# A new order of all steps in a two-layer attention and feed-forward kernel

## The edit

The string ORDER is replaced by another order of the same steps; every function stays as it is. The tables of PSUM banks that are worked out from the order follow it. Core of the diff, the beginning of the list and its end (nearly every line of the list differs):

```diff
-ORDER = """
-ld_pack keys_out warm.0 warm.1 warm.2 warm.3 warm.4 keys stats.A.0 aggr.A.0 values_out warm.5 rstd.A.0 rstd.A.1 rstd.A.2
-normed.A.0 stats.A.1 fuse.0.0 ld_k0 values aggr.A.1 normed.A.1 stats.A.2 heads_k scores_max.0 fuse.0.1 ld_w.0.0 xT.A.0
-scores_out.0 heads_v scores.0 xT.A.1 fuse.0.2 scores.1 heads_k_out ld_v0 aggr.A.2 rstd.B.0 fuse.0.3 xT_out.A.0 probsT.0
-softmax_sum.0 xT.A.2 xT.Z.0 normed.A.2 ld_q0 scores.2 attend.0 softmax_rec.0 softmax_out.0 bias xT_out.A.1 scores_max.1
-scores_out.1 rstd.A.3 softmax.0 fuse.1.0 heads_v_out csplit.0 softmax_sum.1 xT_out.A.2 rstd.B.1 wqo_lo fuse.1.1 rstd.C.0
...
-mix.1.0 hidden_out.5.1 hidden_out.6.0 w2.3 mix.1.1 mix.2.0 hidden.5.0 mix.2.1 mix.3.0 own_sumT_out mix.3.1 mix.4.0 hidden.5.1
-hidden.6.0 mix.4.1 mix.5.0 mix.5.1 hidden_out.6.1 mix.6.0 hidden_out.7.0 hidden.6.1 hidden.7.0 own_sumT hidden_out.7.1
-mix_out.0 hidden.7.1 mix.6.1 own_sum ld_w.3.0 mix.7.0 mix.7.1 mix_out.1 project.0 mix_out.2 project.1 mix_out.3 project.2
-ld_slotT finish project.3 ld_slot
+ORDER = """warm.0 warm.5 ld_k0 keys_out warm.3 warm.2 keys stats.A.0 aggr.A.0 normed.A.0 warm.1 fuse.0.0 values warm.4 xT.A.0 values_out
+ld_pack rstd.A.0 heads_k stats.A.1 aggr.A.1 scores_max.0 fuse.0.1 ld_w.0.0 normed.A.1 stats.A.2 scores.0 scores_out.0 bias
+aggr.A.2 rstd.A.1 heads_v rstd.A.2 softmax_sum.0 ld_x.0 normed.A.2 xT_out.A.0 xT.A.1 ld_b2 fuse.0.2 scores.1 fuse.0.3 probsT.0
+softmax_rec.0 scores_max.1 xT.A.2 softmax_out.0 heads_k_out xT.Z.0 l1_keys xT_out.A.1 attend.0 softmax.0 scores_out.1 rstd.B.0
+fuse.1.0 heads_v_out softmax_sum.1 softmax.1 probsT_out.0 rstd.A.3 rstd.B.1 scores.2 fuse.1.1 csplit.0 attend_out.0 fuse.1.2
+softmax_rec.1 rstd.C.0 probsT.1 wqo_lo xT_out.A.2 xT.A.3 stats.B.0 xT.B.0 attend.1 aggr.B.0 xT_out.Z.0 stats.A.3 aggr.A.3
...
+w2.2 mix.3.0 own_sumT mix.4.0 spread_out.1 hidden_out.3.0 hidden_out.3.1 hidden_out.4.0 mix.1.1 own_split.1 S_out.3
+hidden_out.4.1 hidden.5.0 hidden_out.5.0 own_sumT_out hidden_out.5.1 hidden_out.6.0 w2.3 mix.2.1 mix.3.1 ld_w.3.1 hidden.5.1
+hidden_out.6.1 hidden.6.0 hidden.6.1 hidden_out.7.0 mix.4.1 mix.5.0 hidden.7.0 mix.6.0 hidden_out.7.1 hidden.7.1 mix_out.0
+mix.5.1 mix.7.0 mix.6.1 project.0 mix_out.1 mix.7.1 ld_slotT mix_out.2 project.1 mix_out.3 project.2 finish project.3
```

More of the change, by code:

```diff
@@ L80 @@
-hidden.4.0 hidden_out.3.1 S_out.3 spread_out.1 hidden_out.4.0 hidden_out.4.1 hidden.4.1 own_split.1 hidden_out.5.0 mix.0.1
-mix.1.0 hidden_out.5.1 hidden_out.6.0 w2.3 mix.1.1 mix.2.0 hidden.5.0 mix.2.1 mix.3.0 own_sumT_out mix.3.1 mix.4.0 hidden.5.1
-hidden.6.0 mix.4.1 mix.5.0 mix.5.1 hidden_out.6.1 mix.6.0 hidden_out.7.0 hidden.6.1 hidden.7.0 own_sumT hidden_out.7.1
-mix_out.0 hidden.7.1 mix.6.1 own_sum ld_w.3.0 mix.7.0 mix.7.1 mix_out.1 project.0 mix_out.2 project.1 mix_out.3 project.2
-ld_slotT finish project.3 ld_slot
+ORDER = """warm.0 warm.5 ld_k0 keys_out warm.3 warm.2 keys stats.A.0 aggr.A.0 normed.A.0 warm.1 fuse.0.0 values warm.4 xT.A.0 values_out
@@ new lines @@
+softmax_rec.1 rstd.C.0 probsT.1 wqo_lo xT_out.A.2 xT.A.3 stats.B.0 xT.B.0 attend.1 aggr.B.0 xT_out.Z.0 stats.A.3 aggr.A.3
+fuse.1.3 ld_v0 ld_q0 ffn.0 xT.Z.1 softmax_out.1 xT.Z.2 fuse.2.0 probsT_out.1 normed.A.3 normed.B.0 scores.3 scores_max.2
+scores_out.2 probsT.2 fuse.2.1 xT.B.1 attend.2 softmax.2 softmax_sum.2 fuse.2.2 ffn.1 fuse.2.3 rstd.C.1 softmax_rec.2
+xT_out.B.0 xT_out.A.3 probsT.3 attend_out.1 csplit.1 ld_w.0.1 stats.B.1 l1_values ffn_out.0 xT_out.Z.1 aggr.B.1 xT.C.0
+softmax_out.2 xT_out.Z.2 rstd.B.2 normed.B.1 scores_max.3 probsT_out.2 l1_keys_out attend.3 ld_x.1 scores_out.3 stats.C.0
@@ new lines @@
+fuse.3.0 aggr.C.0 xT_out.B.1 softmax.3 softmax_sum.3 xT.C.1 ld_o0 rstd.B.3 attend_out.2 rstd.C.2 wqo normed.C.0 stats.B.2
+softmax_rec.3 softmax_out.3 ffn_out.1 stats.C.1 rstd.C.3 query.0 fuse.3.1 csplit.2 xT.B.2 fuse.3.2 se_scale probsT_out.3
+aggr.C.1 ffn.2 aggr.B.2 sig.0.0 query.1 sig.0.1 xT_out.C.0 normed.C.1 se_out.0 rstd.D.0 attend_out.3 fuse.3.3 stats.B.3
+se_out.1 xT.C.2 normed.B.2 aggr.B.3 query_out.0 val.0.0 ld_x.2 val.0.1 ld_w.0.2 xT_out.C.1 squares.0 xT_out.B.2 l1_values_out
+xT.Z.3 ffn_out.2 sig.1.0 stats.C.2 ld_w.0.3 sig_out.0.1 ld_bo aggr.C.2 xT.B.3 ld_kv1 proj.0 sig_out.0.0 ld_w.1.0 sig_out.0.3
@@ new lines @@
+ld_w.1.1 rstd.D.1 normed.B.3 ffn.3 sig.1.1 query.2 sig_out.0.2 normed.C.2 query_out.1 squares.1 val.1.0 val.1.1 sig.2.0
+xT_out.C.2 xT.C.3 val_out.0.1 se_out.2 proj.1 sig.2.1 se_out.3 query.3 xT_out.Z.3 sig_out.1.0 val.2.0 proj_out.0 val.2.1
+stats.D.0 xT_out.B.3 csplit.3 xT.D.0 ffn_out.3 aggr.D.0 sig_out.1.1 sig_out.1.3 stats.C.3 aggr.C.3 sig_out.1.2 query_out.2
+sig.3.0 proj.2 normed.C.3 val_out.1.1 proj_out.1 sig_out.2.1 stats.D.1 sig_out.2.0 normed.D.0 xT_out.C.3 sig_out.2.3
+sig_out.2.2 aggr.D.1 ld_w.1.2 ld_x.3 sig.3.1 query_out.3 L_part.0.0 ld_w.1.3 L_part.1.0 val_out.2.1 normed_out.D.0 ld_w.2.0
@@ new lines @@
+xT_out.D.0 sig_out.3.0 sig_out.3.1 normed_out.D.1 sig_out.3.2 normed.D.1 sig_out.3.3 proj_out.2 rstd.D.2 stats.D.2 val.3.0
+val_out.3.1 aggr.D.2 normed.D.2 val.3.1 xT_out.D.1 xT.D.1 proj.3 proj_out.3 stats.D.3 normed_out.D.2 L_part.2.0 rstd.D.3 xT.D.2
+aggr.D.3 L_part.0.1 L_part.1.1 xT_out.D.2 ld_w.2.1 normed_out.D.3 L_part.1.2 fill.1 ld_w.2.3 ld_w.3.2 normed.D.3 xT_out.D.3
+L_out.0 L_out.1 xT.D.3 L_out.2 L_part.2.1 L_part.0.2 own_top.1 fill.0 L_part.0.3 own_top.2 L_part.2.2 w2.0 L_part.1.3 T_out.0
@@ new lines @@
+T_out.1 L_part.2.3 own_sum L_out.3 L.3 w2.1 ld_w.2.2 T.0 L_out.4 T.1 T_out.2 L_out.5 L.4 T.2 T_out.3 L.5 T_out.4 w1.0 L_out.6
+S.0 T.3 T.4 L.6 T.5 S_out.0 ld_w.3.0 own_top.3 own_top.4 S.1 L.7 own_top.5 T_out.5 S_out.1 w1.2 w1.3 w1.1 S.2 hidden.0.0
+own_top.6 L_out.7 own_top.7 S_out.2 T.6 own_topT hidden.0.1 own_topT_out slot_rec T.7 T_out.6 hidden.1.0 hidden_out.0.0
+hidden.1.1 hidden_out.0.1 hidden.2.0 ld_w.3.3 ld_slot hidden.2.1 hidden.3.0 spread hidden_out.1.0 T_out.7 hidden_out.1.1 S.3
+hidden.3.1 mix.0.0 mix.1.0 mix.0.1 ld_qo hidden_out.2.0 hidden_out.2.1 hidden.4.0 spread_out.0 own_split.0 hidden.4.1 mix.2.0
```

## The program it belongs to

```python
x = x + xattn0(layernorm(x), ctx + positions)   # 8 heads, in 4 windows, softmax, bias bo
x = x + ffn0(layernorm(x))                      # 8 groups of 256 tokens: (xg @ W1.T + b1) @ W2.T + b2, nothing between
x = x + xattn1(layernorm(x), ctx)               # 16 heads, sigmoid in place of softmax
xn = rms_norm(layernorm(x)); se = rms_norm(slot_embeds)
logits = xn @ se.T                              # 1024 tokens x 1024 slots
slots = xn.T @ softmax(logits, over expert axis)
out = x + softmax(logits, over all slots) @ (gelu(slots @ w1) @ w2)
```

## The kernel as it stood

| what | value |
|---|---|
| time, median of 3 runs | 213.01 us (212.59 to 213.66) |
| the profiled execution: its span, first to last instruction of the slowest core | 211.6 us |
| spans of the 8 cores in it | 209.0 to 211.6 us |
| granted TensorE clock, every core | 1.000 |
| TensorE busy | 203.6 us (96%), 1540 matmuls |
| VectorE busy | 118.0 us (56%) |
| ScalarE busy | 93.3 us (44%) |
| GpSimd busy | 37.0 us (18%) |
| DMA | 17.78 MB, nearly all before 50 us |
| chain that ended last | TensorE 81%, DMA 8%, SyncE issuing 4%, VectorE 3% |

### Its profile

One profiled execution on the slowest core, in us unless ns is written; L12 is line 12 of the kernel. 1 busy time (PEld: TensorE's weight loads), 2 busy tenths in 40 slices (PEclk: granted clock), 3 DMA queues, 4 the chain that ended last, 5 costly groups with the idle time before them and its releaser, 6 DMA issues.

```text
span 211.6 us, 3842 instructions; the slowest of 8 cores (209.0 to 211.6 us)
## 1 busy us (share of the span) xinstructions
PE 203.6 (96%) x1540; PEld 180.7 (85%) x1540; DVE 118.0 (56%) x261; ACT 93.3 (44%) x163; POOL 37.0 (18%) x52
## 2 busy tenths in 40 slices
PE   8999969999999999998999999999999999999994
PEld 8996858888888878766988899999889999999894
DVE  0025488278785777557555745864497456240651
ACT  3003130223474664568317597444666674130340
POOL 5003103010622412133600204000000000019000
PEclk9999999999999999999999999999999999999999
DMA  6899899996000001400320000000000000000001
GB/s 166 288 320 250 245 349 337 342 339 245 0 3 2 0 3 26 173 3 0 110 91 0 0 3 0 0 3 0 0 0 5 0 0 3 0 2 0 3 0 50
DMA packets 4917, 17.78 MB, mean 84 GB/s; under 512 B 546, under 2 KB 930, under 8 KB 4388
## 3 DMA queue, kind: packets, MB, share of 16 engines
q1 hardware_dynamic: 4900, 17.54, 25.3%
HBM read 17.28 MB, written 0.26 MB: 83 GB/s over the span
## 4 chain that ended last, share of the span: by engine, by line
PE 81%; DMA 8%; SPq 4%; DVE 3%; ACT 2%; issue 1%; POOL 1%; DVEq 0%; ACTq 0%
PE psum L291 17%; PE psum L293 17%; PE psum L292 17%; PE psum L1033 10%; DMA bo_s<-in_bo 8%; PE psum L1095 4%; PE psum L1169 3%; PE psum L897 3%; PE psum L911 2%; PE psum L1022 2%; SPq L329 1%; PE psum L1124 1%; PE psum L1003 1%; SPq L332 1%; PE psum L1075 1%
## 5 line engine op out<-in xcount | busy, mean ns | idle before, releaser
L1033 PE MATMUL psum<-w12r 128*128 128x256 f32 x128 | 30.0, 381 | 0.0
L1033 PEld LDWEIGHTS psum<-w12r 128*128 128x128 f32 x128 | 23.5, 190 | 3.0
L576 ACT ACTIVATE hf<-psum,small 128x512 f32<-128x512 f32 x16 | 10.8, 688 | 22.7 <-PE psum L293 21.2
L291 PE MATMUL psum<-e_lo,xn_hi 128*128 128x256 f32 x64 | 18.3, 285 | 0.0
L291 PE MATMUL psum<-e2T_lo,h_hi 128*128 128x256 f32 x64 | 18.2, 284 | 0.0
L621 DVE BATCH_NORM_STATS2 small<-xs 128x6 f32<-128x256 f32 x32 | 11.9, 413 | 11.3 <-DMA xs<-in_x 11.0
L293 PE MATMUL psum<-e2T_hi,h_hi 128*128 128x256 f32 x64 | 18.1, 283 | 0.0
L292 PE MATMUL psum<-e2T_hi,h_lo 128*128 128x256 f32 x64 | 18.1, 283 | 0.0
L293 PE MATMUL psum<-e_hi,xn_hi 128*128 128x256 f32 x64 | 18.1, 283 | 0.0
L292 PE MATMUL psum<-e_hi,xn_lo 128*128 128x256 f32 x64 | 18.1, 283 | 0.0
L427 POOL TENSOR_TENSOR w_lo<-w_f,w_hi 128x512 fp32r<-128x512 f32 x4 | 5.5, 1397 | 68.8 <-ACT w_hi L448 68.8
(11 more groups left out here) (197 smaller groups left out, 518.2 us busy)
## 6 DMA issues: line engine op xcount, KB each, us to landing
w12r<-in_fw SPq DMA_DIRECT2D x16, 512.0 KB, 16.7
w_f<-in_w SPq DMA_DIRECT2D x2, 1024.0 KB, 5.3
xs<-in_x SPq DMA_DIRECT2D x4, 256.0 KB, 12.0
se_f<-in_slotT SPq DMA_DIRECT2D x1, 1024.0 KB, 18.1
slot_s<-in_slot SPq DMA_DIRECT2D x1, 1024.0 KB, 20.1
wk0s<-in_wk SPq DMA_DIRECT2D x1, 512.0 KB, 6.0
wv0s<-in_wv SPq DMA_DIRECT2D x1, 512.0 KB, 8.2
wq0s<-in_wq0T SPq DMA_DIRECT2D x1, 512.0 KB, 9.8
```

Of the source, the lines that this page charges most:

```text
L291: nc.tensor.matmul(outp, lhs[0], rhs[1], start=start, stop=False, skip_group_check=True)
L576: a_.activation(hf[half][:, :], bank[4 + half], ACT.Gelu, scale=sc["rcol"][:, m:m + 1]).then_inc(g_act, 1)
L1033: last = mm(bank[5][:, m * D:(m + 1) * D], w12r[g % WBUFS][:, w1c + m * P:w1c + (m + 1) * P], w12r[g % WBUFS][:, w2c:w2c + D], start=c == ...
```

## Timing with the edit

Change in run time: -0.46%.

The changed kernel takes 212.55 us (median of 15 runs, 211.74 to 213.12); the kernel before took 213.47 us beside it. The ratio is 0.9954 with a 95% interval of 0.9936 to 0.9972: 0.92 us faster. Times are medians of all runs; ratios and spans leave out disturbed runs, and readings of traces leave out the one core that in three profiled executions ran up to 3.3 us behind the others at a granted clock of 0.984 to 0.992.

The account below looks back on a forecast made before the run. TensorE was taken as the limit nearly everywhere, busy 203.6 of 212 us, with some 3 to 4 us of idle time reachable. 213.0 - 1.2 (front) - 0.2 (attention's end) = 211.6 us; predicted 211.7, range 210.5 to 213.1.

Parts of the forecast that it names:

- The end of the attention: 0.9 us of waiting between 98 and 104 us, for o_f ahead of proj.3: -0.4 us at most, counted as -0.2.
- The wait for the bias: Second attention group, 24 to 30 us: probabilities' transpose no longer waits behind the scaling of bias bo, -1.8 us.
- The moved warm-up group: Warm-up matmuls moved behind the key projection: 1.1 us now paid on the path, about 0.5 us falling into small waits.
- the front: Kernel's start up to the transpose of the probabilities: bias wait gone, warm-up group moved, together about -1.2 us.
- From 110 to 197 us TensorE has no gap to win: The full stretch behind the attention's end: no idle time of TensorE to win, so no term in the sum.
- a stall of hidden.0.0 or own_sumT: Full stretch, w1 splits behind S.1, Pool sum before w2 splits: 1 to 2 us, 214.2 us; slower by over 0.5%: 0.11.

Follow-up runs that it names:

- e2T_lo: Not a run but a buffer: an operand of products behind own_sumT; the first product with its second half waits 0.25 us on the mean core.

## Afterwards

### Why the prediction was right in its sum and wrong in its parts

The main cause of the measured 1 us is the order at the end of the second attention block and ahead of the logits. From fuse.3.0, the first product of the last feed-forward group, to T.0, the first transpose of weights, every core takes 54.9 us instead of 56.15. With that place alone changed in the old kernel (TensorE's order, and the low half of the third group's transposes made ahead of the last normalization on VectorE) the kernel took 212.54 us beside 213.82, a ratio of 0.995 (0.9932 to 0.9968), the same as the whole change (0.9954). I had forecast 211.7 us from 213.0, a ratio of 0.994 (my terms add up to 211.6), and given more chance to a gain of over 0.5% than to one below. Measured were 212.55 us beside 213.47, a gain of 0.46%. That the time would fall by about 1 us was right; the terms were not.

- **The end of the attention was forecast at -0.2 us, and measured -1.25 us on the mean core.** This step was mis-sized. I looked at the one named wait, 0.87 us for the native copy o_f ahead of proj.3, and took it that at most 0.4 us of it can be filled and that what fills it is missing behind proj.3. By the starts of the steps on the mean core 0.55 us were won there. Two more waits lay in the same stretch, ahead of the last transposes (xT.D.3) and behind fill.0, by the starts 0.6 and 0.3 us; they gave 0.3 us each. The first of them stands in the list of waits of the kernel before:

```profile
PE psum L897 <- DVE lnD L645: 0.4, 1, 0.4
```

The new order puts L_part.1.2 and fill.1 ahead of the last transposes, and can do so because VectorE splits the third group's transposes earlier. With TensorE's order alone the old kernel took 214.25 us (1.0017): 1.7 us of new wait for that split ate it all.

- **The wait for the bias was forecast at -1.8 us.** The mechanism was right. With the scaling of the bias alone moved in the old kernel it took 213.33 us beside 214.03 (ratio 0.996, 0.9934 to 0.9985). The size was that of the slowest core of one execution. The wait was 0.6 us on the mean core and nothing on four cores; over the runs the slowest core gained 0.8 us, the mean core 0.3 us. What a late transfer costs has to be read on all cores.
- **The moved warm-up group was forecast to cost 0.6 us net, half of it hidden in small waits.** It was paid in full: with the group put back ahead of the key projection the transpose of the probabilities started 0.69 us earlier, though the key projection itself started 0.64 us later in that execution, and the time was 212.08 us (ratio 0.9938). I also left out that x ahead of the value weights delays these: a new wait of 1.16 us on the slowest core, 0.25 us on the mean core. Keys first and the pack second won little: the projection needs both, and started at 7.52 us on the mean core (7.84 before). In sum the front was 0.2 us better on the slowest core and 0.2 us worse on the mean one, where I had -1.2 us. These are single executions, and the arrival of the transfers moves them. An estimate from more runs: the kernel with GpSimd's sum and the order of L.5 and T.2 put back has the new front, and its mean core took 211.09 us over its runs, beside 210.87 us of the kernel before; its stretches behind probsT.0 are 0.48 us longer in sum, so its front is about 0.3 us shorter. With that in place of the 0.2 us of loss the parts of the whole change add up to -0.85 us, near the measured 0.92.
- **"From 110 to 197 us TensorE has no gap to win" was right, but there was something to lose:** 0.79 us on the mean core. I had named a stall of hidden.0.0 or own_sumT, of 1 to 2 us, only as the way in which the forecast could go wrong. Neither the splits of w1 nor hidden.0.0 stalled; but behind own_sumT, ahead of which GpSimd's sum now runs, TensorE waits 0.25 us (last section). And 0.56 us of the loss lie between T.0 and S.0, the first product of the slots. There ScalarE has a piece of work more than before, the high half of w2.0, right ahead of the first two copies of weights:

```profile
115.56 0.66 ACT L446 ACTIVATE w_hi<-w_f 128x512 fp32r<-128x512 f32 x1
...
116.08 1.97 ACT L446 ACTIVATE e_hi<-psum 128x1024 fp32r<-128x1024 f32 x2
```

In the kernel before the same piece ran at the attention's end, where ScalarE had time:

```profile
100.72 0.63 ACT L448 ACTIVATE w_hi<-w_f 128x512 fp32r<-128x512 f32 x1
```

That this is the cause of the 0.56 us is argued from rows, not isolated by a run. S.0 needs the fourth own_l, ScalarE's scaled copy of the logits, which stands behind the two copies of weights and VectorE's work on them. Counted from T.0, that copy ends at 7.50 us in the kernel before, with S.0 at 8.01; at 7.92 with the attention's end alone changed, S.0 at 8.05; and at 8.43 in the changed kernel, S.0 at 8.57. The last step, 0.51 us, is what the extra piece puts ahead of the copies (they start 1.45 us behind T.0 with the attention's end alone changed and 1.96 us behind it in the changed kernel). What is shown: it isn't that T.0 comes earlier (with the attention's end alone changed T.0 is 0.8 us earlier than before and the stretch to S.0 is 8.05 us, against 8.01 before and 8.57 in the changed kernel), and it isn't the order of L.5 and T.2 (with that put back it stayed at 8.57 us).

So the two terms of the front, too large by 0.9 to 1.4 us, met one that was too small (the attention's end by 1.05 us) and one left at nothing (a loss of 0.8 us), and the sum came out near the measured one. That was luck. The order made of the two good places alone was not tried.

### What to carry to other kernels

In a kernel of in-order queues a step that waits for a transfer holds back everything behind it on its engine; put it right ahead of its first user, and read its cost on all cores, since the slowest core of one execution is the one where the transfer was late. Moving work into a wait pays only if every engine's list has the producer of that work early enough: look for the first operand of the moved step, and move its producer as well. In a full stretch there is nothing to win but something to lose: an extra piece on a side engine ahead of the work that feeds the limit can come back in the time (here argued from rows: 0.56 us).

### What the runs showed of the hardware

VectorE and GpSimd slow each other. The timeline of the changed kernel, 160 to 182 us, slowest core, where GpSimd's sum now runs beside the splits of the hidden layer:

```profile
167.58 2.40 POOL L430 TENSOR_TENSOR part_sum<-own_l 128x1024 f32<-128x1024 f32 x1 [49.98 <-ACT own_l L583]
...
169.53 0.73 DVE L813 CAST h_hi<-hf 128x512 fp32r<-128x512 f32 x1 [3.13 <-ACT hf L574]
...
170.06 1.36 POOL L432 TENSOR_TENSOR part_sum<-part_sum 128x512 f32<-128x512 f32 x1
...
170.30 1.67 DVE L609 TENSOR_TENSOR h_lo<-hf,h_hi 128x512 fp32r<-128x512 f32 x1
...
171.50 1.07 POOL L434 TENSOR_TENSOR part_sum<-part_sum 128x256 f32<-128x256 f32 x1
```

The copy h_hi took 0.73 us and the subtraction h_lo 1.67 us beside GpSimd's additions, and the last addition 1.07 us; a later h_hi, beside GpSimd's next work, took 1.52 us. In the kernel before the same two instructions of VectorE ran with GpSimd idle:

```profile
166.89 0.43 DVE L815 CAST h_hi<-hf 128x512 fp32r<-128x512 f32 x1 [0.78 <-ACT hf L576]
...
167.35 0.69 DVE L611 TENSOR_TENSOR h_lo<-hf,h_hi 128x512 fp32r<-128x512 f32 x1
```

0.43 and 0.69 us; and the last addition took 0.73 us there, with VectorE idle. The clearest case stands earlier in the changed kernel, where VectorE's scaling of the probabilities met a subtraction of GpSimd:

```profile
54.06 2.36 POOL L421 TENSOR_TENSOR wqo_lo<-wqo_f,wqo_hi 128x1024 fp32r<-128x1024 f32 x1 [1.78 <-ACT wqo_hi L446]
...
54.35 2.35 DVE L729 TENSOR_TENSOR probs<-probs,small 128x256 f32<-128x256 f32 x1
```

The scaling takes 0.42 us alone, and here ended 0.28 us behind GpSimd's instruction. Of VectorE's 6.9 us more of busy time 4.7 us are in the sixteen h_hi and sixteen h_lo, and 1.9 us in this one scaling. Most of it costs nothing, as TensorE does not wait for it. It does behind own_sumT, where the first product with the second half of e2T_lo waits 0.25 us on the mean core; from mix.0.0 to project.1 the core takes 0.26 us more than before. That the stretched instructions ahead of e2T_lo make this wait is argued from the rows. The Trainium skill, page "SBUF — State Buffer", section "SBUF: two separate sides", says that VectorE and GpSimd share one pair of ports as an exclusive lock when VectorE has two SBUF inputs or a two-port mode. The trace agrees where VectorE reads two tiles of SBUF: the scaling (0.42 to 2.35 us) and h_lo (0.69 to 1.67 us). The copy h_hi has one input and was stretched too (0.42 to 1.52 us, ending 0.3 us behind GpSimd's instruction); in which mode it ran, no run shows.

The warm-up matmuls start at a lower pace, and when they come to the full one differs from core to core. TensorE by the microsecond, core 4 before (us; busy PE and the matmul records that fall in the row, two records to each of these matmuls; PEclk, DMA share, GB/s):

```profile
3.00:4.00 1.00, 1.00 (x7) 1.00 0.81 237
4.00:5.00 1.00, 1.00 (x10) 1.00 1.20 250
5.00:6.00 1.00, 1.00 (x11) 1.00 0.42 119
```

and core 2 after:

```profile
3.00:4.00 1.00, 1.00 (x7) 1.00 1.01 299
4.00:5.00 1.00, 1.00 (x7) 1.00 0.85 151
5.00:6.00 1.00, 1.00 (x6) 1.00 0.60 190
```

The granted clock reads 1.00 (the level of 2.4 GHz) in every one of these rows, yet on the first core 7 records fall in the microsecond from 3 us and 10 or 11 in each later one, while on the second it is still 6 or 7 in the rows from 4 and 5 us. 20 warm-up matmuls took 6.22 us on the one and 16 took 6.67 us on the other. It is not the kernel: in the same execution of the kernel before, core 0 took 7.46 us for its 20. Why the pace changes when it does, no run here shows. So on core 2 the shorter warm-up of the changed kernel ended at 7.65 us, later than the longer one on core 4 of the kernel before (7.20 us).
